# Four stages with common ends become one program per engine: a transformer layer with routed experts

## The edit

The four functions return one program for each engine, and one block runs them one after another; where a stage's end protected a buffer, a wait on a semaphore by name takes its place. Constants of attention are set at the end of GpSimd's part of stage 1, in front of the ones of kst. Stacks 0 and 1 and the first values are loaded inside stage 1, two to four chunks before its end. The q and k parts lie in DRAM by feature and then head, so a row of a stack is one run for all four heads; wq and wk come in that order and wv by head, each as one matrix of 256 columns. The residual lies in DRAM as one run per partition. The load of the next group's maxima goes ahead of the feed loads of routing. The experts' weights are loaded one expert per group from group 2, the biases after that. The pads at the end of routing are split between SyncE and ScalarE. Tiles of stage 4 reuse buffers of stages 2 and 3.

```diff
@@ load_stack, load_residual
-            eng.dma_start(qst[row:row + HD, slot].rearrange("e a h n -> e (a h) n"),
-                          qparts[part, pair, group % 2].rearrange("x e n -> e x n")).then_inc(stack_in[slot], 16)
-            eng.dma_start(kst[row:row + HD, slot], kparts[k, pair, heads].rearrange("(h e) n -> e h n", e=HD)
-                          ).then_inc(stack_in[slot], 16)
+            eng.dma_start(qst[row:row + HD, slot].rearrange("e a h n -> e a (h n)"),
+                          qparts[part, pair, group % 2].rearrange("a (e h) n -> e a (h n)", e=HD)
+                          ).then_inc(stack_in[slot], 16)
+            eng.dma_start(kst[row:row + HD, slot].rearrange("e h n -> e (h n)"),
+                          kparts[k, pair, heads].rearrange("(e h) n -> e (h n)", e=HD)).then_inc(stack_in[slot], 16)
...
+def load_values(eng, early, vrows, group):
+    src = vrows[group // 2, :, (group % 2) * GH * HD:(group % 2 + 1) * GH * HD]
+    eng.dma_start(early["vraw"][:, group % 2], src.rearrange("(t p) n -> p t n", p=P)).then_inc(early["v_in"][group % 2], 16)
...
-    eng.dma_start(feed["xz"][:, n % RESIDUALS], feed["residual"][n].rearrange("(t p) d -> p t d", p=P)
+    eng.dma_start(feed["xz"][:, n % RESIDUALS], feed["residual"][n].rearrange("p (t d) -> p t d", d=D)
@@ build
+        block = ctx.enter_context(nc.Block())
+        @block.sync
+        def _(sp):
+            first[0](sp)
+            second[0](sp)
+            third[0](sp)
+            fourth[0](sp)
...
@@ projections, sync
             for i in range(0, N2 - 2):
                 for u in range(2):
                     chunk(i, u)
+                    if i == N2 - 3:
+                        for v in range(2):
+                            sp.wait_ge(parts_out[v], 96)
+                            sp.wait_ge(v_out[v], 32)
+                        load_stack(sp, stacks, u)
+            load_values(sp, early, vrows, 0)
             for u in range(2):
                 chunk(N2 - 2, u, load=False)
-            for u in range(2):
-                sp.wait_ge(parts_out[u], 96)
-            load_stack(sp, stacks, 0)
             for u in range(2):
                 chunk(N2 - 1, u, ahead=False)
-            load_stack(sp, stacks, 1)
@@ projections, gpsimd
-            pool.wait_ge(rstd2_ready, NCH)
-            pool.memset(kst[KROWS:MROWS], 1.0)
+            pool.memset(causal[:, :], 0.0).then_inc(causal_set, 1)
...
+            pool.memset(early["vst"][:, :, :, :], 0.0).then_inc(v_columns_set, 1)
...
+            pool.memset(kst[KROWS:MROWS], 1.0).then_inc(link["ones_set"], 1)
+            pool.wait_ge(link["ones_set"], 1)
@@ projections, scalar
-                    act.dma_start(wqkv[:, n, k].rearrange("p (h e) -> p h e", h=H),
-                                  w[:, k * P:(k + 1) * P, :].rearrange("h p e -> p h e")).then_inc(wqkv_in, 16)
+                    act.dma_start(wqkv[:, n, k], w[k * P:(k + 1) * P]).then_inc(wqkv_in, 16)
@@ attention, sync
                 store(group, 0)
+                if group + 1 < GROUPS:
+                    for half in range(2):
+                        if OWNER["m%d" % half]:
+                            load_max(group + 1, half)
                 if group >= GROUPS - 2:
...
                             load_attention(sp, feed, n)
                             load_residual(sp, feed, n)
-                if group + 1 < GROUPS:
-                    for half in range(2):
-                        if OWNER["m%d" % half]:
-                            load_max(group + 1, half)
@@ attention, scalar
+            act.wait_ge(link["router_dve"], 10)
+            for u in range(2):
+                act.wait_ge(link["xz_out"][u], 16 * (NCH // 2))
+                act.wait_ge(link["parts_out"][u], 96 * (NCH // 2))
+                act.wait_ge(link["v_out"][u], 32 * (NCH // 2))
...
-                if group < 4:
-                    for e in range(group * E // 4, (group + 1) * E // 4):
-                        load_expert(e)
+                if 2 <= group < 2 + E:
+                    load_expert(group - 2)
+                elif group == 2 + E:
+                    load_biases()
@@ attention, tensor
             pe.wait_ge(pad_set, 1)
+            pe.wait_ge(link["rest_ready"], 4 * NCH)
             for fill in range(LEAD):
                 fill_buffer(fill)
                 if fill == EARLY:
+                    pe.wait_ge(link["v_copied"], 2 * NCH)
+                    pe.wait_ge(link["router_dve"], 10)
...
+            pe.wait_ge(link["ones_set"], 1)
@@ routing, sync and scalar
+        def pad(eng, e):
+            row = eng.value_load(ends[0:1, e:e + 1], min_val=0, max_val=E * REGION)
+            eng.dma_start(dealt[bass.ds(row, P), :], nobody[:, :]).then_inc(pads_out, 16)
...
-            for e in range(E):
-                row = sp.value_load(ends[0:1, e:e + 1], min_val=0, max_val=E * REGION)
-                sp.dma_start(dealt[bass.ds(row, P), :], nobody[:, :]).then_inc(pads_out, 16)
+            for e in range(E // 2):
+                pad(sp, e)
...
+            act.wait_ge(tables_set, 9)
+            act.wait_ge(ends_ready, 1)
+            for e in range(E // 2, E):
+                pad(act, e)
@@ mlp, sync
+            sp.wait_ge(link["tiles_set"], 2)
+            for dealt_chunks in link["sent"]:
+                sp.wait_ge(dealt_chunks, 16 * CT * NCH // 4)
             over_tiles(sp, tile)
```

More of the change, by code:

```diff
@@ L174, in build @@
         stacks = qparts, kparts, qst, kst, stack_in
-        projections(nc, psum, c, wo_in, x, ln_w, ln_b, wq, wk, wv, wo, w_red, wg,
-                    stacks, vrows, xz_dram)
+        early = dict(
+            vraw=sb("vraw", [P, 2, ST, GH * HD]), vst=sb("vst", [P, 2, ST, GH * VW]), mneg=sb("mneg", [P, 2, 2, GH * CT]),
+            mparts=sb("mparts", [P, 2, 4, GH * CT], BF16), mrest=sb("mrest", [P, 2, GH * CT]),
+            mT=sb("mT", [PARTS * GH * CT, 2, P], BF16), causal=sb("causal", [P, S], BF16),
+            masked_row=sb("masked_row", [P, 2, S], BF16), v_in=[sem(f"v_in{g}") for g in range(2)],
+            causal_set=sem("causal_set"), v_columns_set=sem("v_columns_set"), pad_set=sem("pad_set"))
+        link = dict(
+            ones_set=sem("ones_set"), rest_ready=sem("rest_ready"), v_copied=sem("v_copied"), router_dve=sem("router_dve"),
+            parts_out=[sem(f"parts_out{u}") for u in range(2)], v_out=[sem(f"v_out{u}") for u in range(2)],
+            xz_out=[sem(f"xz_out{u}") for u in range(2)], step_taken=sem("step_taken"), oT_ready=sem("oT_ready"),
+            sent=[sem(f"sent{u}") for u in range(4)], tiles_set=sem("tiles_set"))
+        first = projections(nc, sem, psum, c, link, early, wo_in, x, ln_w, ln_b, wq, wk, wv, wo, w_red, wg,
+                            stacks, vrows, xz_dram)
         w1 = sb("w1_sb", [P, E * DK * FF])
@@ L191, in build, with _, projections @@
                      aT_ready=sem("aT_ready"), wo_ready=sem("wo_ready"), x1_ready=sem("x1_ready"))
[L192 to L197, removed]
+        second = attention(nc, sem, psum, c, link, early, stacks, vrows, feed, tail, route, (W1, b1, W2, b2),
+                           (w1, b1s, w2, b2s), experts_in, wo_in)
+        third = routing(nc, sem, psum, c, link, feed, tail, route, dealt, tile_row, tile_expert)
+        fourth = mlp(nc, sem, psum, link, early, c["ident"], experts_in, w1, w2, b1s, b2s, tile_row, tile_expert,
+                     route["aT"], dealt, out)
+        block = ctx.enter_context(nc.Block())
[5 more added lines that the diff above has]
+            fourth[0](sp)
+        @block.gpsimd
+        def _(pool):
+            first[1](pool)
+            second[1](pool)
+            third[1](pool)
+            fourth[1](pool)
+        @block.vector
+        def _(dve):
+            first[2](dve)
+            second[2](dve)
+            third[2](dve)
+            fourth[2](dve)
+        @block.scalar
+        def _(act):
+            first[3](act)
+            second[3](act)
+            third[3](act)
+            fourth[3](act)
+        @block.tensor
+        def _(pe):
+            first[4](pe)
+            second[4](pe)
+            third[4](pe)
+            fourth[4](pe)
+def projections(nc, sem, psum, c, link, early, wo_in, x, ln_w, ln_b, wq, wk, wv, wo, w_red, wg,
                 stacks, vrows, xz_dram):
@@ L236, in projections @@
         consts_set, half_set, ln_in, wqkv_in = sem("consts_set"), sem("half_set"), sem("ln_in"), sem("wqkv_in")
-        router_in, router_dve, router_other = sem("router_in"), sem("router_dve"), sem("router_other")
+        router_in, router_dve, router_other = sem("router_in"), link["router_dve"], sem("router_other")
         x_in = [sem(f"x_in{u}") for u in range(2)]
@@ L243, in projections, with sync @@
         xz_ready = sem("xz_ready")
-        xz_out = [sem(f"xz_out{u}") for u in range(2)]
+        xz_out = link["xz_out"]
         turned, yT_ready = sem("turned"), sem("yT_ready")
         qk_ready, v_ready = sem("qk_ready"), sem("v_ready")
```

(101 more changed lines are left out.)

18 lines of the change are left out of this document (4 added, 14 removed).

## What the kernel has to compute

```python
x = x + attn(layernorm(x))                 # attn normalises again, with weight and bias, and adds its own input
x = x + ffn(layernorm(x))                  # ffn adds nothing of its own

def attn(x):
    y = layernorm(x) * ln_w + ln_b
    q, k, v = y @ wq[h], y @ wk[h], y @ wv[h]        # per head
    weights = softmax(causal(q @ k.T / 4))
    return (weights @ v, heads side by side) @ wo + x

def ffn(h):
    logits = (h @ w_red) @ (wg / norm(wg)).T
    score, e = max and argmax of softmax(logits)     # one expert for each token
    return (gelu(h @ W1[e] + b1[e]) @ W2[e] + b2[e]) * score
```

## Baseline

| | us |
|---|---|
| median of 3 runs | 1489.48 (1488.47 to 1498.31) |
| the profiled execution | 1494.65, span 1492.9 |
| TensorE busy in the span | 1360.5 (91%) |
| VectorE busy | 1124.0 (75%) |
| ScalarE busy | 959.5 (64%) |
| GpSimd busy | 457.1 (31%) |
| mean granted TensorE clock | 0.96 of 2.4 GHz |

### One profiled run, no edit

How to read it: one execution, slowest core, us unless ns; L and a number is a source line. 1 busy time by engine, 2 the same in 40 slices (tenths; PEclk the granted TensorE clock), 3 DMA queues, 4 the chain that set the end, 5 groups by cost and what they waited for, 6 DMA issues and landing times. The chain is left out here.

```text
span 1492.9 us, 47904 instructions
## 1 busy us (share of the span) xinstructions
PE 1360.5 (91%) x18797; PEld 904.3 (61%) x18797; DVE 1124.0 (75%) x3166; ACT 959.5 (64%) x1929; POOL 457.1 (31%) x852
## 2 busy tenths in 40 slices
PE   4999958889999999999999999998899749999997
PEld 2566532555555555555555555554588649999996
DVE  5888839889899989899998898986286745555553
ACT  4777542778788888888887787876422235555553
POOL 3222402222222222223232222222177622222222
PEclk9999986999999999999999999998999769999998
DMA  6999696779475747574757575763677432222220
GB/s 159 290 274 283 192 248 92 146 185 176 74 115 86 116 84 117 83 123 85 122 89 98 84 116 84 111 89 117 172 246 247 150 101 71 69 71 71 72 69 25
DMA packets 212672, 194.05 MB, mean 130 GB/s; under 512 B 72797, under 2 KB 177502, under 8 KB 212320
## 3 DMA queue, kind: packets, MB, share of 16 engines
q1 hardware_dynamic: 181824, 163.53, 53.1%
q0 software_dynamic: 6480, 16.92, 3.1%
q10 hardware_dynamic: 24144, 10.52, 2.8%
HBM read 112.77 MB, written 78.27 MB: 128 GB/s over the span
## 5 line engine op out<-in xcount | busy, mean ns | idle before, releaser
L914 DVE CUSTOM_DVE_ANT_0 masked_row<-psum,causal 128x640 bf16<-128x640 f32 (+7 forms) x1024 | 713.3, 754 | 99.5 <-PE psum L948 91.0
L862 ACT ACTIVATE pT<-psum 128x512 f32<-128x512 f32 (+2 forms) x1248 | 618.9, 579 | 157.2 <-PE psum L982 143.8
L982 PE MATMUL psum<-qst,kst 99*32 99x512 bf16 (+15 forms) x6144 | 442.8, 317 | 17.1 <-DMA qst<-mT 7.2
L948 PE MATMUL psum<-kst,qst 96*32 96x512 bf16 (+13 forms) x6144 | 401.0, 320 | 36.6 <-POOL mparts L768 16.6
L1004 PE MATMUL psum<-pT,vst 128*32 128x512 f32 (+3 forms) x3072 | 341.8, 490 | 2.6 <-issue 2.2
L982 PEld LDWEIGHTS psum<-qst,kst 99*32 99x32 bf16 x6144 | 187.4, 95 | 205.9 <-ACT pT L862 110.3
L801 POOL TENSOR_SCALAR_AFFINE_SELECT pT<-pT 128x512 f32<-128x512 f32 x256 | 161.5, 637 | 399.7 <-ACT pT L862 399.6
L948 PEld LDWEIGHTS psum<-kst,qst 96*32 96x32 bf16 x6144 | 169.9, 96 | 161.4 <-DVE mneg L914 91.1
L1577 PE MATMUL psum<-hT_m,w1t 128*128 128x128 f32 x1136 | 139.8, 277 | 0.0
L1461 POOL DMA_INDIRECT out<-orow,token_m x71 | 69.9, 985 | 212.0 <-DVE orow L1506 212.0
L1590 PE MATMUL psum<-w_sb,gT 128*128 x568 | 134.4, 380 | 0.0
(11 more groups left out here) (138 smaller groups left out, 1242.1 us busy)
## 6 DMA issues: line engine op xcount, KB each, us to landing
qst<-qparts SPq DMA_DIRECT2D x192, 128.0 KB, 6.5
kst<-kparts SPq DMA_DIRECT2D x192, 128.0 KB, 6.9
attn_dram<-oT SPq DMA_DIRECT2D x64, 256.0 KB, 4.8
qparts<-parts SPq DMA_DIRECT2D x64, 192.0 KB, 4.2
kparts<-parts SPq DMA_DIRECT2D x32, 384.0 KB, 5.4
rows_m<-dealt SPq DMA_DIRECT2D x71, 130.0 KB, 2.1
xt<-L_attn_x_in SPq DMA_DIRECT2D x16, 512.0 KB, 5.7
xz_dram<-xz SPq DMA_DIRECT2D x16, 512.0 KB, 4.3
```

The costliest lines, as they stand in the source:

```text
L862: act.activation(pT[:, n % 3, h0:h0 + nh, 0:cols], psum[:, 4 + number % SB, 0:nh * cols].rearrange("p (h n) -> p h n", h=nh), ACT.Exp, sca ...
L914: dve.tensor_tensor_reduce(masked_row[:, buf, a * cols:(a + 1) * cols], flat[:, at0:at0 + cols], causal[:, S - cols:S], -1.0, 3e38, ALU.ad ...
L948: mm = pe.matmul(dst[c0:c0 + STRIP, at0 + t0:at0 + end], q[:, c0:c0 + STRIP], kst[0:KROWS, slot, h, t0:end], start=True, stop=(t1 < cols o ...
L982: mm = pe.matmul(psum[c0:c0 + STRIP, 4 + number % SB, a * cols + skip:(a + 1) * cols], kst[0:MROWS, slot, h0 + a, j * P + c0:j * P + c0 + ...
```

## On the chip

Run time went down by 2.5%.

The changed kernel takes 1455.51 us (median, 1454.55 to 1459.35) against 1493.89 for the kernel before, timed beside it: a ratio of 0.9748, 95% interval 0.9699 to 0.9797. That is 38.4 us less; the sum of the prediction was 38. The two profiled spans, 1492.9 and 1453.9 us, differ by 39.0 us. Medians are of four runs, and the interval of the ratio is about 7 us to either side.

What follows compares the result with a forecast made beforehand. Stages were held bound by TensorE in their middles, with removable waits where they meet; 2 + 4 + 16 + 6.5 + 5 + 6, less 1.5, is 38 us: 1449 us, 8 times in 10 between 1436 and 1466.

Steps and rivals of the forecast that it cites:

- some more in routing: In routing: perhaps some further gain beside the summed 38 us, given no size of its own.
- Start of stage 1: shorter loads on ScalarE: Start of stage 1: contiguous weights shorten ScalarE's loads until the second chunk's normalisation takes their place; about 2 us.
- The fill of kst: Near stage 1's end: GpSimd's long fill meets only tensor_tensor work, no longer stretching four normalisations on VectorE; about 4 us.
- New waiting from the early stack loads: In stage 1: stack loads moved beside its stores cost 1 to 2 us of new waiting.
- The common end before attention: Before attention: TensorE's 16.55 us idle goes, as all its first fill needs is there earlier; 16 us.
- The maxima of the last group: Last group of attention: turned maxima go ahead of the feed loads, ending TensorE's 6.8 us wait; 6.5 us.
- Attention itself: Within attention: wider packets lie off the path and gain nothing.
- Routing's start: Start of routing: no wait of VectorE for the common end, earlier loads, residuals in wider packets; 5 us.
- its end: End of routing: pads halved over two queues and no common end bring the last stage's first rows about 6 us forward.

Runs made afterwards that it cites:

- changed, twice the issues: Changed kernel with each expert's two loads cut into two of half the size, four issues on ScalarE per group: 1461.42 us, ratio 0.9805 to the kernel before.

## Looking back

### Why the prediction was right in its sum and wrong in its steps

The prediction was 1449 us, 1436 to 1466; measured were 1455.5, and 38.4 us gained where 38 had been summed. That the sum met the measurement is luck: 15.0 us came from inside attention, where nothing had been forecast, and nearly as much was missing from other steps. The time itself was 6.5 us off, 4.4 of it because the kernel before took 1493.9 us beside the changed one and not the 1489.5 known before; most of the rest is the "some more in routing" that was taken off beside the sum and did not come.

**What made the gain.** The largest part, 15.0 of 39.0 us by the traces, lies inside attention. With the old narrow layout of the stacks and the bunched loads of the experts put back, but no common end, the kernel took 1472.8 us, so these two are worth 17.2 us: 9.7 by the layout alone (1465.2 us), 6.9 by the spread alone (1462.4). By the traces the stretch between the ends of groups 0 and 29 is longer by 16.9 us with both put back, and by 7.4 and 7.2 us with one. With the common ends put back alone the kernel took 1467.5 us, so the ends themselves are worth 11.9 us. The other 9 us or so are a difference, not a run: stack loads and constants that no longer stand before an end, less what the early stack loads cost.

**Start of stage 1: shorter loads on ScalarE, 2 us forecast.** The loads left ScalarE 8 us earlier and the first products of q and k came 2.05 us earlier, but these 16 products took 9.82 us where they had taken 8.52, so what follows them was only 0.8 us ahead. The line of the kernel before:

```profile
21.35 8.52 PE L581 MATMUL psum<-yT,wqkv 128*128 128x512 f32 x16 [1.63 <-ACT yT L483]
```

The products started 0.85 us apart until 24.8 us and 0.43 us apart from then on; before the change the same step came at 24.2 us. 0.85 us is the pace of the clock's lower level, 1.2 in place of 2.4 GHz: from 195.5 to 202.2 us, where the granted clock was 0.50, such products also started 0.85 us apart. In six more kernels, each the changed one with one or two things put back or altered behind this place, the step came between 22.2 and 25.4 us, and the products of v were 0.5 to 2.0 us earlier than before the change. The mechanism was right; the clock was left out of the term, and the 0.8 us are those of one execution.

**The fill of kst, 4 us forecast.** GpSimd's long fill had stretched four normalisations on VectorE, and was to come later, beside work that it does not stretch. The normalisations take 1.37 us in every earlier chunk; they went from 11.47 to 3.88 us, and the 10.33 us fill now meets tensor_tensor work, which keeps its length (0.68 and 1.21 us). With the stack loads late, TensorE finished stage 1 at 201.52 us against 207.56 before; 0.5 us of that is the start, so up to 5.6 us are the fill's; the 4.5 us of waits that TensorE had after the fill are gone. In the changed kernel the gain is covered by the next point. The Trainium skill, "SBUF — State Buffer", section "SBUF: two separate sides", says that VectorE and GpSimd share a pair of ports as an exclusive lock, which only some VectorE operations ask for; both halves of that agree with these numbers.

**New waiting from the early stack loads, 1 to 2 us forecast.** Wrong, and the largest miss among the ends: it was 9.3 us. Stacks issued two to four chunks before the end of stage 1 queue ahead of the stores of the parts; ScalarE waited 10.0 us for those stores, TensorE idled 6.62 us, and from 196 to 207 us its granted clock was 0.72 on the mean, so in part the lower of its two levels, 1.2 in place of 2.4 GHz. With the loads back where they had been the first fill came at 202.06 us and not 211.36, and the kernel took 1451.3 us. What the prediction missed is what one store waits that finds a stack of 1.5 MB ahead of it: the two stores that ScalarE waited for longest landed 9.0 and 8.7 us after their issue, against 4.1 and 5.7 with the stack loads late.

**The common end before attention, 16 us forecast.** TensorE's idle time until GpSimd had set constants behind the end was to go. Right: 16.6 us by the marks. Most of it was what had to be done before the end, as the ends put back in the changed kernel cost only 3.79 us there.

**The maxima of the last group, 6.5 us forecast.** Their load was to go ahead of the feed loads of routing, and TensorE's wait of 6.8 us with it. Wrong: 1.5 us by the marks, and even that is not safe. Group 31 needs two halves. The change moved the load of one ahead of the feed loads of routing; the other is still issued behind them, and TensorE waited 5.16 us for it. In those six kernels, with the same order of loads, this wait was 5.0 to 8.7 us.

**Attention itself, nothing forecast.** Wrong: 15.0 us between the ends of groups 0 and 29. The step that failed held wider packets to be worth nothing because the stacks' transfers lie off the path, and the spread of the experts' loads was not in the sum at all. Stacks did land in time in both kernels. But the experts' loads were issued by ScalarE between two exponentials, and TensorE waited for the next exponential: 4.8 us in four waits before the change, and 9.4 us in five with only the bunched loads put back, against 2.6 us in one in the changed kernel; that one, there in both, lies behind an issue of the biases. And the narrow layout cost 0.28 us in each group, with no wait for a stack in the trace; through what, no run shows.

**Routing's start, 5 us, and its end, 6 us forecast.** At the start a wait for the common end was to go, loads were to come earlier and residuals wider; at the end the eight pads were to be split over two queues. The first sum came 3.8 us earlier, close to the 3.6 us that the prediction had it wait for the end alone, but nothing more came of earlier loads and wider residuals: routing itself took 0.9 us longer. The end gave 5.8 us; of that 4.0 are the end's own, by the marks of the kernel with the ends put back.

### What to carry to other kernels

A common end is worth what stands before it: empty it first (constants, late loads), and the end itself may cost 4 us and not 17, as the one before attention did here. Once no end stands there, a load needs only to be on time; moved ahead into a stage whose transfers are dense already (DMA engines 93% busy on the mean from 60 to 140 us of the kernel before), it delays the stores that hand buffers back. And read a stage's pace group by group before calling its transfers free: issues on a busy engine and the number of packets can cost some tenths of a microsecond in every group, with no wait for data to show for it.

### What the hardware showed beyond what was expected

Much of attention's time lost to layout and bunching shows in TensorE's longer pauses, and most of them stand in one relation to the loading of code. The table counts, from the traces between 270 and 1000 us, TensorE's idle times over 0.7 us, and those that end 1.2 to 2.1 us after a 16,384-byte packet of the instruction queue q8 has landed. Such packets come every 6.5 us, so that about one in seven would do so by chance.

| kernel | pauses | us in all | behind a code packet |
|---|---|---|---|
| before | 16 | 21.1 | 13 |
| changed | 6 | 8.1 | 6 |
| changed, common ends back | 8 | 11.5 | 8 |
| changed, stack loads late | 5 | 6.4 | 5 |
| changed, narrow layout | 10 | 13.3 | 10 |
| changed, bunched loads | 12 | 16.4 | 10 |
| changed, both | 13 | 20.7 | 12 |
| changed, twice the issues | 13 | 15.0 | 7 |

q8 is taken for TensorE's code by its count, on the page of the kernel before and of the changed one alike:

```profile
q8 instruction: 151, 2.47, 0.8%
```

The Trainium skill, "Runtime: NRT & Kernel Launch", section "Instruction fetch mechanics", says that an engine's code is refilled in blocks of 16 KiB, 256 instructions each, and that this is mostly hidden. 151 blocks of 256 are 38,656 instructions; TensorE has 37,594 of products and weight loads, so the count agrees. Hidden it is at most of some 110 blocks in this stretch; 13 of them before the change, and 5 to 12 in the other kernels, have such a pause behind them. Some of these pauses also lie beside an issue on ScalarE, as the one at 507 us in the changed kernel, beside a 3.19 us issue of the biases. That code arrives later when more packets and bytes are under way would explain why the pauses grow from 8.1 to 20.7 us with the narrow layout and the bunched loads; it is not shown. The packets themselves take 1.20 to 1.26 us on the mean in each of these traces, the changed kernel and the two with only the ends or the stack loads put back lie between 6.4 and 11.5 us, bunched loads and more issues bring pauses behind ScalarE's issues as well, and no experiment changed the code alone.
